# A decoder layer: expert outputs scattered to token order, and the last batch's rows entered by a one-hot product

## The edit

- The row scatter of the last batch is replaced: its tokens enter the transposed rows as a product with one-hot planes (`place`); only 9 values a row (token, weights, experts) are scattered, to `last_rows`. The row loads wait for batches 0 to 2.
- Down products are scaled by the slot's weight when copied out, and scattered group by group (`rows_out`, 16 indirect DMAs) to `token_rows`, which was zeroed earlier. Six tiles are then loaded whole and summed by three additions. Tiles 6 and 7 keep the one-hot product, now unweighted.
- The quantisation scales of the second block are split between ScalarE and VectorE; the router's steps are cut finer; broadcasts go by transposes; all four orders are new.

```diff
-MIXED = (5, 6, 7)
+MIXED = (6, 7)
+NLD = NT - len(MIXED)
...
             for i in range(NZ):
                 sp.dma_start(xz[:, n * i:n * (i + 1)], zeros[:, 0:n]).then_inc(sg["xp_zeroed"], 16)
+            sp.dma_start(xm_dram.rearrange("(p a) d -> p (a d)", p=P), zeros[:, 0:SLOTS * NMETA // P]
+                         ).then_inc(sg["xp_zeroed"], 16)
+            yz = y_dram.rearrange("(p a) d -> p (a d)", p=P)
+            for i in range(2 * NLD):
+                sp.dma_start(yz[:, 512 * i:512 * (i + 1)], zeros).then_inc(sg["xp_zeroed"], 16)
...
-            sp.wait_ge(sg["scaledT_w"], B)
-            sp.wait_ge(sg["scaledT_c"], B)
-            load_experts(E - 4, 4)
...
-            for b in range(B):
+            for b in range(B - 1):
                 sp.wait_ge(scattered[b], 16 * NJ * TOPK)
+            sp.wait_ge(sg["heads_done"], NHU // 2)
...
+            wait_filled(sp, ("xpT", NS // 2 - 1))
+            load_experts(E - 4, 4)
+            sp.wait_ge(scattered[B - 1], 16 * NJ * TOPK)
+            slots = xm_dram.rearrange("(i two p) d -> two p i d", two=2, p=CAP)
+            for side in range(2):
+                sp.dma_start(meta_last[side * XR:side * XR + CAP], slots[side]).then_inc(ld["meta_last"], 16)
+
+            sp.wait_ge(sg["y_scattered"], 16 * NPAIR)
+            for t in range(NLD):
+                sp.dma_start(summed[:, t, :], y_dram.rearrange("(t p k) d -> t p (k d)", t=NLD, p=P)[t]
+                             ).then_inc(ld_tiles[t], 16)
...
                     for k in range(KD):
                         for s in range(2):
-                            last = turn(bank(step)[:, k * 256 + s * P:k * 256 + (s + 1) * P],
-                                        rows[:, 2 * i + s, k * P:(k + 1) * P])
+                            nc.tensor.matmul(bank(step)[:, k * 256 + s * P:k * 256 + (s + 1) * P],
+                                             rows[:, 2 * i + s, k * P:(k + 1) * P], ident, start=k + s == 0,
+                                             stop=True, is_transpose=True, skip_group_check=True)
+
+                    for j in range(NJ):
+                        pe.wait_ge(sg["place_ready"], j + 1)
+                        for k in range(KD):
+                            last = nc.tensor.matmul(
+                                bank(step)[:, k * 256:(k + 1) * 256], h3[:, (B - 1) % 2, j, k * P:(k + 1) * P],
+                                place[:, j].rearrange("p e c -> p (e c)")[:, i * 256:(i + 1) * 256],
+                                start=False, stop=True, skip_group_check=True)
...
-                    empties(copy(ybuf(g), bank(("dn", g))), ("dn", g))
+                    act.wait_ge(sg["row_weights"], 1)
+                    for i in range(2):
+                        last = copy(ybuf(g)[:, i * D:(i + 1) * D], bank(("dn", g))[:, i * D:(i + 1) * D],
+                                    wsel[:, TOPK, 2 * g + i:2 * g + i + 1])
+                    empties(last, ("dn", g))
...
+                    v.tensor_tensor(
+                        place[:, j], c_(C_PLACE, CAP).rearrange("p (o c) -> p o c", o=1).broadcast_to([P, E, CAP]),
+                        rt[:, 11, j * E:(j + 1) * E].rearrange("p (e o) -> p e o", o=1).broadcast_to([P, E, CAP]),
+                        ALU.is_equal).then_inc(sg["place_ready"], 1)
...
+                    dve.wait_ge(ld_tiles[t], 16)
+                    link(v.tensor_tensor(summed[:, t, 0:2 * D], summed[:, t, 0:2 * D], summed[:, t, 2 * D:], ALU.add))
+                    link(v.tensor_tensor(summed[:, t, 0:D], summed[:, t, 0:D], summed[:, t, D:2 * D], ALU.add))
+                    v.tensor_tensor(xres[:, t, :], xres[:, t, :], summed[:, t, 0:D], ALU.add
+                                    ).then_inc(sg["combined"], 1)
...
+                    wait_emptied(pool, ("dn", g_))
+                    for i in range(2):
+                        g.indirect_dma_start(
+                            out=y_dram, out_offset=bass.IndirectOffsetOnAxis(ap=yrow[:, 2 * g_ + i:2 * g_ + i + 1],
+                                                                             axis=0),
+                            in_=ybuf(g_)[:, i * D:(i + 1) * D], in_offset=None,
+                            bounds_check=NLD * P * TOPK - 1, oob_is_err=False).then_inc(sg["y_scattered"], 16)
```

More of the change, by code:

```diff
@@ L49 @@
 NZ = 10
-MIXED = (5, 6, 7)
-FINISH = ("combine", 0), ("mix", 5), ("combine", 1), ("mix", 6), ("combine", 2), ("combine", 3), ("mix", 7), (
-    "combine", 4)
+MIXED = (6, 7)
+NLD = NT - len(MIXED)
+NZERO = NZ + 1 + 2 * NLD
+FINISH = ("combine", 0), ("combine", 1), ("mix", 6), ("combine", 2), ("combine", 3), ("combine", 4), ("mix", 7), (
+    "combine", 5)
 I = 128
@@ L93 @@
[L93 to L97, removed]
+setup hT:1 hT:5 fused:7 fused:6 prepM:37 prepM:40 latT:1 latT:4 q:60 u:6 u:3 attention prepM:76 prepM:54 q:37 s s
@@ L98 @@
+y_last s_up:4 tail r_pos:1 s_up:5 x_T:2 s_gate:0 s_gate:3 x_back:47 s_up:2 s_down:0 x_qT:73 x_mm:5 s_down:4 s_down:1
+x_back2:35 x_qT2:32 x_mm2:6 r_T:2 r_logit:4 s_gate:3 s_up:0 r_pos:1 xpT:6 xpT:5 xpT:2 xpT:7 gate_up:2 gate_up:6
+gate_up:4 gate_up:3 hidT:1 hidT:0 xpT:7 hidT:4 hidT:2 down:3 down:0 down:1 down:2 gate_up:5 gate_up:4 gate_up:1
+gate_up:7 hidT:5 hidT:4 hidT:1 down:3 hidT:4 down:3 down:5 down:4 s_down:3 mix:3 mix:2
 """
 SCALAR_ORDER = """
-hT hT fused fused prepM latT prepM latT q u u prepM prepM e e q prepM e u u e t t prepM e e q t t e u u hT e t t v e
@@ L119 @@
[L119 to L123, removed]
+setup ln1_stats ln1_norm latents prepM prepM latents r r prepM prepM ln1_stats r r m m prepM prepM n m m n n n m m
@@ L124 @@
+s_silu r_slots r_slot2 x_mm s_mul x_gate x_smooth2 x_back2 x_wscale2 x_round2 s_add s_add s_add x_mm2 r_stats r_norm
+r_score r_groups r_best r_mask r_top r_choose r_pick r_weights place place r_slots r_slot2 xpT xpT s_silu s_mul
+gate_up gate_up gate_up gate_up slot_weights token_rows onehot onehot onehot onehot onehot onehot gate_up gate_up
+gate_up gate_up onehot onehot onehot onehot onehot onehot onehot onehot onehot onehot s_add combine combine mix
+combine combine combine mix combine
 """
@@ L131 @@
-scatter scatter scatter scatter x_gate r_stats r_choose scatter scatter scatter scatter scatter scatter scatter
-scatter gather gather gather gather gather
+setup ln1_stats fused fused r r r r ln1_stats n n n n r r n n n n n n r r fused fused n n r r r r n n n n r r n n n n
+ln1_stats ln1_stats n n n fused r fused n n r x_stats x_T fused fused n n n r r n n n n r r x_gate n n n n r_stats r r
+r n r x_stats n n r r x_T n n n n n n n x_gate r r n n n n r_stats r_choose scatter scatter scatter scatter n n n n
@@ L133 @@
+x_stats r r r r x_T scatter scatter scatter n n n n n n x_gate n n n n scatter r_choose r_stats x_stats x_T scatter
+scatter scatter scatter scatter scatter scatter x_gate scatter r_choose scatter scatter r_stats scatter scatter
+scatter scatter scatter scatter r_choose scatter scatter scatter scatter scatter scatter scatter scatter rows_out
+rows_out rows_out rows_out rows_out rows_out rows_out rows_out
 """
@@ L138, in steps_of @@
 def steps_of(kind):
-    if kind in ("setup", "attention", "tail", "slot_weights"):
+    if kind in ("setup", "attention", "tail", "slot_weights", "token_rows"):
         return [(kind,)]
@@ L149, in steps_of @@
         return [(kind,) + u for u in UNITS]
-    if kind in ("hT", "fused", "latents", "latT", "y_first", "y_last", "y_add"):
+    if kind == "place":
+        return [(kind, j) for j in range(NJ)]
+    if kind in ("hT", "fused", "latents", "latT", "y_first", "y_last", "y_add", "x_bn"):
         return [(kind, t) for t in range(NT)]
@@ L155, in steps_of @@
         return [(kind, i) for i in range(NS // 2 if kind == "xpT" else NPAIR)]
-    if kind in ("gate_up", "hidT", "down"):
+    if kind in ("gate_up", "hidT", "down", "rows_out"):
         return [(kind, g) for g in range(NG_E)]
@@ L159, in steps_of @@
         return [step for step in FINISH if step[0] == kind]
-    if kind == "gather":
-        return [(kind, t) for t in range(NT) if t not in MIXED]
     return [(kind, b) for b in range(B)]
@@ L358, in decoder_layer @@
         scat = sb("slot_scatter", [P, NT, TOPK], U32)
[L359 to L365, removed]
+        yrow = sb("token_row", [P, NPAIR], U32)
+        summed = reg_a[:, 0:NLD * TOPK * D].rearrange("p (t m) -> p t m", t=NLD)
+        ld = {k: sem("ld_" + k) for k in ("consts", "x0", "x1", "x2", "x3", "wkva", "side", "small", "late", "meta", "meta_last")}
+        ld_tiles = [sem(f"ld_tiles{t}") for t in range(NLD)]
         ld_fold = [sem(f"ld_fold{i}") for i in range(NQ)]
@@ L380, in decoder_layer @@
         scattered = [sem(f"scattered{b}") for b in range(B)]
-        y_stored = [sem(f"y_stored{g}") for g in range(NG_E)]
-        gathered = [sem(f"gathered{i}") for i in range(8)]
         block = stack.enter_context(nc.Block())
@@ L700, in _ @@
                     for j in range(NJ):
-                        last = mm(bank(item)[:, j * P:(j + 1) * P],
```

(118 more changed lines are left out.)

191 lines of the change are left out of this document (102 added, 89 removed).

## The program it belongs to

```python
topk_idx, topk_w = _router(x, router_w, e_bias)
...
valid = pos < C                                   # C = 40 rows an expert
dest = e_sorted * C + jnp.where(valid, pos, 0)
...
Xp = x[slots_token].reshape(E, C, d)
G = jnp.einsum('ecd,edi->eci', Xp, W_gate)
U = jnp.einsum('ecd,edi->eci', Xp, W_up)
Y = jnp.einsum('eci,eid->ecd', jax.nn.silu(G) * U, W_down)
Yf = Y.reshape(EC, d) * slots_w[:, None]
out = jnp.zeros((T, d), x.dtype).at[slots_token].add(Yf)
shared = jax.nn.silu(x @ shared_gate.T) * (x @ shared_up.T) @ shared_down.T
return (out + shared).reshape(b, s, d)
```

## Where the time went without the edit

| | before |
|---|---|
| median time | 391.01 us |
| the profiled execution's own time, span | 392.92 us, 390.9 us |
| busy PE, DVE, POOL, ACT | 317.0, 233.0, 203.5, 187.6 us |
| chain that ended last, by engine | PE 42%, DVE 21%, issue 12%, POOL 12%, ACT 6%, DMA 5% |

### Profiler output for the unedited kernel

One profiled execution on the slowest core, in us unless ns is written; L12 is line 12 of the kernel. 1 busy time (PEld: TensorE's weight loads), 2 busy tenths in 40 slices (PEclk: granted clock), 3 DMA queues, 4 the chain that ended last, 5 costly groups with the idle time before them and its releaser, 6 DMA issues.

```text
span 390.9 us, 6715 instructions
## 1 busy us (share of the span) xinstructions
PE 317.0 (81%) x2024; PEld 221.3 (57%) x2024; DVE 233.0 (60%) x902; ACT 187.6 (48%) x584; POOL 203.5 (52%) x274
## 2 busy tenths in 40 slices
PE   2779999999999989999897987996932527998960
PEld 1345656566886656755666664784821414656850
DVE  2348557355367777987899778379644711380343
ACT  2336769668568977179852788321320001432000
POOL 1217866668558462397897999403500160001774
PEclk9989999999999999999999999998865575999995
DMA  8999630000001000000000052230040005122453
GB/s 301 406 385 314 257 122 2 2 2 2 0 1 43 0 2 2 2 0 8 34 9 5 9 201 85 80 123 0 6 161 21 1 2 139 56 78 85 129 141 109
DMA packets 18183, 32.44 MB, mean 83 GB/s; under 512 B 4185, under 2 KB 12116, under 8 KB 17508
## 3 DMA queue, kind: packets, MB, share of 16 engines
q1 hardware_dynamic: 15652, 28.77, 21.1%
q0 software_dynamic: 2496, 3.25, 3.3%
HBM read 26.88 MB, written 8.84 MB: 91 GB/s over the span
## 4 chain that ended last, share of the span: by engine, by line
PE 42%; DVE 21%; issue 12%; POOL 12%; ACT 6%; DMA 5%; POOLq 1%; DVEq 0%; ACTq 0%; SPq 0%
PE psum L512 32%; PE psum L521 10%; POOL expert_rows L1546 3%; DMA region_b<-expert_out,slot_gather 2%; POOL region_t L1514 2%; POOL region_b L1560 2%; POOL region_t L1513 1%; DVE bn_stats L1065 1%; DVE q_rope_tmp L1134 1%; ACT region_t L929 1%; DVE region_x L1156 1%; DVE q_chunk L1139 1%; ACT region_r L868 1%; ACT region_t L927 1%; POOL rstd L1501 1%
## 5 line engine op out<-in xcount | busy, mean ns | idle before, releaser
L512 PE MATMUL psum<-region_h,region_b 128*128 128x256 f32 (+1 forms) x352 | 73.7, 347 | 1.6 <-issue 1.2
L1514 POOL TENSOR_SCALAR region_t<-region_t,prob_rsums 128x256 f32<-128x256 f32 x64 | 61.8, 966 | 0.0
L512 PEld LDWEIGHTS psum<-region_h,region_b 128*128 128x128 f32 x352 | 52.6, 191 | 11.6 <-issue 7.0
L1513 POOL TENSOR_SCALAR region_t<-region_t,prob_rsums 128x128 f32<-128x128 f32 x64 | 39.8, 622 | 26.5 <-DVE prob_rsums L1146 25.7
L512 PE MATMUL psum<-region_c,region_h 128*128 128x512 f32 (+1 forms) x128 | 47.6, 621 | 0.0
L1560 POOL DMA_INDIRECT region_b<-expert_out,slot_gather x20 | 20.5, 1026 | 44.4 <-DMA expert_out<-region_h 38.6
L1546 POOL DMA_INDIRECT expert_rows<-h_moe,slot_scatter x32 | 33.2, 1039 | 15.2 <-DVE slot_scatter L1391 8.0
L868 ACT ACTIVATE region_t<-psum 128x384 f32<-128x384 f32 x64 | 30.4, 491 | 14.9 <-PE psum L521 14.7
L927 ACT ACTIVATE region_t<-region_x,neg_max 128x128 f32<-128x128 f32 x64 | 25.8, 403 | 23.9 <-DVE neg_max L1156 20.7
L521 PE MATMUL psum<-consts,region_t 128*128 128x128 f32 x192 | 31.8, 281 | 3.5 <-POOL region_t L1514 3.5
L512 PE MATMUL psum<-w_folded_out,region_g 128*128 128x256 f32 (+1 forms) x136 | 32.3, 383 | 0.0
(11 more groups left out here) (206 smaller groups left out, 631.2 us busy)
## 6 DMA issues: line engine op xcount, KB each, us to landing
region_b<-in_expert_w_dram SPq DMA_DIRECT2D x10, 384.0 KB, 4.1
region_a<-in_fold_w_dram SPq DMA_DIRECT2D x3, 1152.0 KB, 9.8
region_a<-in_expert_w_dram SPq DMA_DIRECT2D x9, 384.0 KB, 8.8
expert_out<-region_h SPq DMA_DIRECT2D x8, 256.0 KB, 2.2
region_c<-in_expert_w_dram SPq DMA_DIRECT2D x5, 384.0 KB, 4.8
side_inputs<-in_expert_w_dram SPq DMA_DIRECT2D x4, 384.0 KB, 4.4
expert_rows<-region_g SPq DMA_DIRECT2D x10, 132.5 KB, 11.6
region_h<-expert_rows SPq DMA_DIRECT2D x5, 256.0 KB, 4.7
```

What stands on the lines that cost most here:

```text
L512: return nc.tensor.matmul(out_, lhsT, rhs, start=first, stop=last)
L1513: g.tensor_scalar(pr[:, 0:P], pr[:, 0:P], rsum[:, hn, 0:1], None, ALU.mult)
L1514: g.tensor_scalar(pr[:, P:3 * P], pr[:, P:3 * P], rsum[:, hn, 1:2], None, ALU.mult).then_inc(sg["probs_normed"], 1)
```

## Measured

Faster: a run takes 5.9% less time than it did.

| | before | after |
|---|---|---|
| median time | 391.51 us (390.93 to 392.37) | 368.22 us (367.16 to 369.92) |
| ratio, 95% interval | | 0.9409 (0.9385 to 0.9432) |
| profiled execution, span | 392.92 us, 390.9 us | 368.39 us, 366.3 us |

The account below looks back on a forecast made before the run. From the end of attention it saw one dependent chain, not an engine limit: weights near 340 us, sixteen scatters to about 361, landing 2.1 us later, then some 14 us, ending near 378. It predicted 377 us, range 368 to 386.

Parts of the forecast that it names:

- the few microseconds allowed either way: Attention: uncertainty the prediction allowed around its count of zero for the new order.
- The reordered attention I count as zero: Attention: new step order expected to gain nothing because TensorE is nearly full, give or take a few microseconds.
- One to two microseconds on the last batch's chain from the split scales: Last batch's chain: two of four scale copies move from ScalarE to VectorE, saving 1 to 2 us.
- The early start of the expert products: After the last batch's choice: products can start about 13 us earlier than the transposes did.
- The planes: One-hot planes after the choice (306.9): weights about 2 us, two comparisons of 1.4 us each, ready near 312.
- The 20 added products: One-hot entry on TensorE: 20 more matmuls of 256 columns, about 7.6 us at 0.38 us each.
- The products: Expert products on TensorE: should end some 6 us earlier, near 350 us.
- The weights gate every copy, late behind the expert loads: Down-product copies: slot weights wait for last scatter, fifth transposition and four expert loads of 4.4 us, until near 340.
- The tail behind the weights: Kernel end: scatters to about 361, landing 2.1 us later, then some 14 us, ending near 378.
- Sixteen scatters at 1.3 us: Output scatters after the weights near 340: sixteen at 1.3 us each, lasting to about 361.
- From their landing to the end: Last step: six tile loads, three additions each (1.55 us a tile) and a 2.7 us store, some 14 us.
- The structure's total: Gain of both data-path parts together, given as 12 to 13 us forecast.

## Afterwards

### Why the prediction was right in its direction and too small in its size

The time fell from 391.51 to 368.22 us, where 377 were forecast. Two causes of like size made it, and the prediction counted only one of them. The larger is the new order of the steps: with all other parts of the change kept and the order of the kernel before put back, the kernel took 382.23 us, so the orders made 14.0 us. The other is the new data path: with the new orders kept and both of its parts undone (the one-hot entry of the last batch's rows and the scatter of the outputs), it took 380.33 us, so the structure made 12.1 us. The two sum to 26.1, more than the 23.3 us gained. Part of that is seen behind the choice of the last batch's experts, where the old structure took 86.2 us in the new order and 84.6 in the kernel before. The time lies at the very edge of the stated range (368 to 386). That it is still inside is luck, owed to the few microseconds allowed either way and to no mechanism that was foreseen.

- **"The reordered attention I count as zero" failed; this is the main miss.** Its reason was that TensorE is nearly full there. But a full busy share leaves the order open. Up to the last attention addition to the residual TensorE was busy 234.2 of 261.2 us before, and 229.5 of 254.0 after. With the old order alone put back, that addition came at 262.0 us again. Of the 7.2 us, 3.3 show in the traces as a place in VectorE's list. In the kernel before, the last output product of attention ended at 257.9 us, but VectorE had router steps of the third batch ahead of the addition, which began at 261.2. In the kernel after, these steps stand ahead of both additions and run while TensorE is still at the output products; the last product ended at 254.0, and the addition began at once. The last output product and the last addition, in the timelines of the kernel before:

```profile
256.79 1.13 PE L512 MATMUL psum<-w_folded_out,region_g 128*128 128x256 f32 x4
...
261.23 0.42 DVE L1162 TENSOR_TENSOR x_residual<-psum,x_residual 128x256 f32<-128x256 f32 x1
```

The same in those of the kernel after:

```profile
246.80 7.17 PE L526 MATMUL psum<-w_folded_out,region_g 128*128 128x256 f32 x32
...
254.01 0.42 DVE L1185 TENSOR_TENSOR x_residual<-psum,x_residual 128x256 f32<-128x256 f32 x1 [0.40 <-PE psum L526]
```

The other 4.0 us (257.9 to 254.0) lie in the attention itself. The new order groups like steps: up to the last output step, the kind of step changes 178 times in TensorE's written list, in the old one 247 times. Which of the many moves gives the 4.0 us was not isolated. The busy times of all engines up to the last addition, first of the kernel before:

```profile
sum 261.20, PE 234.18 PEld 159.77 DVE 171.46 ACT 166.33 POOL 162.82; mean PE 78.06 PEld 53.26 DVE 57.15 ACT 55.44 POOL 54.27
```

The same of the kernel after:

```profile
sum 254.00, PE 229.50 PEld 159.80 DVE 176.09 ACT 160.94 POOL 154.65; mean PE 76.50 PEld 53.27 DVE 58.70 ACT 53.65 POOL 51.55
```

- **"One to two microseconds on the last batch's chain from the split scales" fits, but the chain lost 7.2.** From the last attention addition to the choice of experts it took 45.1 us before and 37.9 after; with the new content in the old order 43.2. The content made 1.9, of which the split scales were not undone alone, and the order the other 5.3, which the prediction did not look for. In the old order VectorE runs the third batch's weights and slots one after the other ahead of the last batch's first smoothing; in the new one the slots come after its rounding. Putting back the old order of only that chain, on VectorE, TensorE and ScalarE, cost 5.0 us (373.19).
- **The early start of the expert products was right, their price was short.** The planes were forecast 5.7 us behind the choice (its start, in both kernels) and were ready 5.5 us behind it (the two comparisons took 1.49 us each; 1.4 was a low reading of rows that give about 1.5). The 20 added products were put at 7.6 us and kept TensorE busy for 11.1. The 0.38 us taken for a product was the length of one matmul record; a product shows as two records that overlap. At the full clock a group of four products took 1.73 us, 0.43 each, and the first group, at the lower clock (0.55 granted from 296.0 to 299.6 us), 3.52. The products were said to end some 44 us behind the choice; the last copy ended 52.0 us behind it.
- **"The weights gate every copy, late behind the expert loads" was right, and in its place too:** forecast about 34 us behind the choice, measured 32.9. Its cost was not drawn out, though: products whose copies wait until then cannot end early. The last batch's values were in memory near 311.1 us (last scatter at 309.0, 2.1 us to landing). Their load then stood on SyncE's queue behind the wait for the fifth transposition (to 316.0) and the issue of four expert loads of 384 KB (to 317.8), and landed 5.29 us after its own issue; TensorE stood still for 3.9 us until 327.4, and ran the products behind that at a lower clock. With that load moved ahead of the wait and of the expert loads the kernel took 359.32 us, 8.9 less, of which 6.2 lie behind the choice. In that kernel the same load, issued until 309.2 us, was used without a wait at 312.8, so it landed within 3.6 us. Most of the delay was thus the wait and the issue (4.9 and 1.8 us), and some 1.7 us the slower landing. The Trainium skill, page "DMA: Bandwidth & Descriptors", section "Queues, rings and completion order", says that each DMA engine takes the descriptors of one ring in ring order. The slower landing behind the expert loads fits that, but no run here tells it from a share of the DMA engines with loads still under way.
- **So the one-hot entry gave 1 to 2 us where its early start suggests 9.** With the rows scattered whole the first products started 8.9 us later, and the kernel took 370.18 us, 2.0 more (1.1 behind the choice). There the slot weights came no earlier, 33.9 us behind the choice, but they were in time for the later products: nothing waited for them, TensorE did not stop, and the last copy ended 52.8 us behind the choice, against 52.0. With the weights made early, by the moved load, the entry is worth more: 68.2 us from the choice to the end, against 75.5 with the rows scattered whole.
- **The tail behind the weights was about right.** Sixteen scatters at 1.3 us were forecast and seen (326.6 to 348.0, with one gap of 1.6). From their landing to the end, 14 us were forecast and 17.0 measured. The scatter path is 11.5 us shorter than the gathers from the last copy on, but the late weights take back 5.5: with the gathers put back alone the kernel took 373.81 us, 5.6 more.

The structure's total was thus nearly as forecast (12 to 13 us, measured 12.1). Undone one at a time its two parts cost 2.0 and 5.6 us, together 12.1, as undoing either one also does away with the wait for the late weights. The terms of that forecast add up to about 71 us from the choice to the end (an end at 377, where 378 was said), and 74.4 were measured; nearly all of the difference is the last step, from the landing of the scatters on. The orders were forecast at nothing and were worth 14.0 us with all else kept.

### What to carry to other kernels

A rewritten order of steps is a change by itself, also where the leading engine looks full: cut both traces at the same few events and compare the parts, before giving the gain to the new data path. A written list runs in order: a step that is ready can stand behind steps that could come earlier or later, here for 3.3 us. A small load that gates many later steps should be issued ahead of waits and large loads that are needed later; look on a shared queue for what stands in front of it. Part gains of a change that meet in one gate do not add: undo each alone and both together.

### What the runs showed of the hardware that was not expected

A stop of TensorE of 3.9 us (323.4 to 327.4, waiting for a copy) was followed by a granted clock of 0.66 in the mean from 328 to 336 us, so part of that stretch ran at 1.2 GHz and part at 2.4; matmul records that take 380 ns elsewhere took about 640 ns there. In the two kernels without the stop (the load moved ahead; the rows scattered whole) the clock was 1.00 in the same stretch. The 32 records behind the stop took 6.6 us, and 3.6 us in the kernel with the rows scattered whole. So the wait cost more than its own length.

With the same order of attention, the last attention addition came between 251.5 and 254.3 us in the profiles of six kernels. In the kernel after (254.0) the granted clock was 0.89 from 230 to 240 us, where the other five had 1.00; why the other late one (both structural parts undone, 254.3) was late was not followed up. Up to 2.8 us of a difference between two profiles can thus lie ahead of what was changed, so the parts above are counted from the choice on, and the sizes taken from the times of several runs. Those may contain such a part too, as the 8.9 us of the moved load show, of which 6.2 lie behind the choice.
